# A grouped 3x3 convolution on TensorE: 32-row rests in one block per eight groups, banks that rotate, and the wrapping eight groups' middle four as 64-row products

## The diff under test

There are eight banks in one rotating set: group number i of octet n uses bank (n + i) mod 8, and the accumulator of octet n uses bank (n + 1) mod 8. An octet's first products are now: the rests of the even groups, the rests of the odd groups, then the eight mains; the second products of the octet before follow as one block. The odd rests wait for the combine of the octet two before. In the wrapping octet the rests are 32 rows as elsewhere, and the middle groups 2, 3, 4, 5 have their 128 rows taken as two products of 64 rows each: lower half of one group beside the upper half of another, and then the halves exchanged, behind a semaphore. The work of ScalarE, VectorE and the DMA queue is placed elsewhere in the step, `y_res` has two buffers, and each pass loads 4 sets of rests' weights where it loaded 6.

```diff
-BANKS = 6
+ORDER_WRAPPED = (2, 4, 3, 5, 0, 6, 1, 7)
+BANKS = 8
+OCTETS = 2 * STEPS
 HB = 16
 RING = 7
-RESTS = 6
+RESTS = 4
...
-        hid = [bank(f"d_hid{b}") for b in range(BANKS)]
-        acc = [bank(f"d_acc{o}") for o in range(2)]
+        banks = [bank(f"d_bank{b}") for b in range(BANKS)]
...
+            return p * WPP + o * OCT + order_of(p, o)[pos % OCT]
+
+        def order_of(p, o):
+
+            return ORDER_WRAPPED if 2 * p + o == KT - 1 else ORDER
+
+        def hid(octet, i):
+
+            return banks[(octet + i) % BANKS][:, 0:COLS]
+
+        def acc(octet):
+
+            return banks[(octet + 1) % BANKS]
...
-                engine.wait_ge(second_done, n // 4 - 3)
+                engine.wait_ge(second_done, n // OCT - 1)
...
-                    if pos in (0, 2, 4) and step + 2 < STEPS:
-                        relu_and_hi(step + 2, pos // 2)
-                    if pos in (8, 10):
-                        residual_relu(step, (pos - 8) // 2)
+                    if pos == 0 and step + 2 < STEPS:
+                        relu_and_hi(step + 2, 2)
+                    if pos in (10, 12):
+                        residual_relu(step, (pos - 10) // 2)
...
+                octet = 2 * step + o
+                dve.wait_ge(second_done, octet + 1)
...
+                    if pos == 1 and step + 2 < STEPS:
+                        for t in range(2):
+                            lo(step + 2, t)
+                    if pos == 9:
+                        for o in range(2):
+                            residual_sum(step, o)
                     dve.wait_ge(first_done, n + 1)
                     wait_h_slot(dve, n)
                     k = group_at(step, pos)
-                    nc.vector.tensor_scalar(h[:, n % HB, :], hid[n % BANKS][:, 0:COLS], pv("hid_b")[:, k:k + 1], 0.0,
+                    nc.vector.tensor_scalar(h[:, n % HB, :], hid(n // OCT, n % OCT), pv("hid_b")[:, k:k + 1], 0.0,
                                             ALU.add, ALU.max).then_inc(h_dve, 1)
-                    if pos in (1, 9) and step >= 1:
-                        combine(step - 1, pos // 8)
-                    if pos in (5, 7):
-                        residual_sum(step, (pos - 5) // 2)
-                    if pos in (3, 5, 7) and step + 2 < STEPS:
-                        lo(step + 2, (pos - 3) // 2)
-                    if pos in (11, 13, 15) and step + 3 < STEPS:
-                        window_sum(step + 3, (pos - 11) // 2)
-                    if pos == 11 and p + 1 < PASSES and at in W_AT:
+                    if pos == 3 and step + 2 < STEPS:
+                        lo(step + 2, 2)
+                    if pos in (7, 11, 15) and step + 3 < STEPS:
+                        window_sum(step + 3, (pos - 7) // 4)
+                    if pos == 7 and step >= 1:
+                        combine(step - 1, 1)
+                    if pos == 13 and p + 1 < PASSES and at in W_AT:
                         weights(p + 1, W_AT.index(at))
-            for o in range(2):
-                combine(STEPS - 1, o)
+                    if pos == 15:
+                        combine(step, 0)
+            combine(STEPS - 1, 1)
...
-            def rest_products(step, o, rests):
+            upper, lower = slice(0, P // 2), slice(P // 2, P)
+
+            def rest_products(step, o, odd):
 
                 p, r, _ = place(step)
                 for n, (w, side) in enumerate(((w_hi, v_hi), (w_lo, v_hi), (w_hi, v_lo))):
-                    for j, tile, first, size, index in rests:
+                    for q in range(4):
+                        j, tile = 2 * q + odd, o + (q + 1) % 2
                         dr, dc = SHIFTS[shift_of(p * WPP + o * OCT + j, 2 * p + tile == KT)]
-                        rows = slice(first, first + size)
-                        nc.tensor.matmul(hid_of(step, o, j), w[p % 2][rows, WPP + index, :],
+                        rows = slice(q * QUARTER, (q + 1) * QUARTER)
+                        nc.tensor.matmul(hid(2 * step + o, order_of(p, o).index(j)),
+                                         w[p % 2][rows, WPP + 2 * o + odd, :],
                                          two_rows(side[rows], tile, r + dr, NB + NB * dc), start=n == 0, stop=False)
 
             def main_products(step, o, j):
                 p, r, _ = place(step)
-                wraps = 2 * p + o == KT - 1
-                if j in (0, 1) or wraps and j in (2, 3):
-                    tile = o
-                elif j in (6, 7) or wraps:
-                    tile = o + 1
-                else:
-                    tile = WT + o
-                dr, dc = SHIFTS[shift_of(p * WPP + o * OCT + j, wraps and tile == 2)]
+                tile = o if j in (0, 1) else o + 1 if j in (6, 7) else WT + o
+                dr, dc = SHIFTS[shift_of(p * WPP + o * OCT + j, tile == 2 and p == PASSES - 1)]
                 for n, (w, side) in enumerate(((w_hi, v_hi), (w_lo, v_hi), (w_hi, v_lo))):
-                    ins = nc.tensor.matmul(hid_of(step, o, j), w[p % 2][:, o * OCT + j, :],
+                    ins = nc.tensor.matmul(hid(2 * step + o, order_of(p, o).index(j)), w[p % 2][:, o * OCT + j, :],
                                            two_rows(side, tile, r + dr, NB + NB * dc), start=False, stop=n == 2)
                 ins.then_inc(first_done, 1)
 
-            def first_quad(quad):
-                step, at = divmod(quad, 4)
-                p, o, odd = step // CHUNKS, at // 2, at % 2
-                if at == 0:
+            def half_products(step, o, js, halves, then):
+
+                p, r, _ = place(step)
+                for n, (w, side) in enumerate(((w_hi, v_hi), (w_lo, v_hi), (w_hi, v_lo))):
+                    for j, half in zip(js, halves):
+                        tile = o + 1 if half == upper else o
+                        dr, dc = SHIFTS[shift_of(p * WPP + o * OCT + j, tile == 2)]
+                        ins = nc.tensor.matmul(hid(2 * step + o, order_of(p, o).index(j)), w[p % 2][half, o * OCT + j, :],
+                                               two_rows(side[half], tile, r + dr, NB + NB * dc),
+                                               start=False, stop=n == 2 and then is first_done)
+                        if n == 2:
+                            ins.then_inc(then, 1)
+
+            def wrapped_products(step, o):
+                pairs, count = ((2, 4), (3, 5)), 4 * (step % CHUNKS)
+                for js in pairs:
+                    half_products(step, o, js, (lower, upper), half_done)
+                for n, js in enumerate(pairs):
+                    pe.wait_ge(half_done, count + 2 * n + 2)
+                    half_products(step, o, js, (upper, lower), first_done)
+
+            def first_octet(octet):
+                step, o = divmod(octet, 2)
+                p = step // CHUNKS
+                wraps = 2 * p + o == KT - 1
+                if o == 0:
                     if step % CHUNKS == 0:
                         pe.wait_ge(w_step, 6 * (p + 1))
                     pe.wait_ge(mix_done, 4 * min(step + 2, STEPS))
-                if quad >= 1:
-                    pe.wait_ge(h_act, 2 * quad - 1)
-                    pe.wait_ge(h_dve, 2 * quad - 1)
-                if 2 * p + o == KT - 1:
-                    rest_products(step, o, ((2 + odd, o + 1, 0, 2 * QUARTER, 4 + odd),
-                                            (4 + odd, o, 2 * QUARTER, 2 * QUARTER, 4 + odd)))
-                    rest_products(step, o, ((odd, o + 1, 0, QUARTER, 2 * o + odd),
-                                            (6 + odd, o, 3 * QUARTER, QUARTER, 2 * o + odd)))
+                for odd in range(2):
+                    if octet >= 1:
+                        pe.wait_ge(h_act, 4 * (octet - 1) + (4 if odd or wraps else 3))
+                        pe.wait_ge(h_dve, 4 * (octet - 1) + (4 if odd else 3 if wraps else 2))
+                    if octet >= 2 and odd:
+                        pe.wait_ge(comb_done, octet - 1)
+                    rest_products(step, o, odd)
+                if wraps:
+                    wrapped_products(step, o)
+                    for j in (0, 6, 1, 7):
+                        main_products(step, o, j)
                 else:
-                    rest_products(step, o, [(2 * q + odd, o + (q + 1) % 2, q * QUARTER, QUARTER, 2 * o + odd)
-                                            for q in range(4)])
-                for j in range(odd, OCT, 2):
-                    main_products(step, o, j)
-
-            def second_quad(quad):
-                step, at = divmod(quad, 4)
-                p, o, odd = step // CHUNKS, at // 2, at % 2
-                if at == 0 and step % CHUNKS == 0:
+                    for j in ORDER:
+                        main_products(step, o, j)
+
+            def second_octet(octet):
+                step, o = divmod(octet, 2)
+                p = step // CHUNKS
+                if o == 0 and step % CHUNKS == 0:
                     pe.wait_ge(w_out_in, 16 * (p + 1))
```

(106 more changed lines are left out.)

## The computation

```python
shifts = [x] + [x shifted by (r, c) for r in (-1, 0, 1) for c in (-1, 0, 1) if (r, c) != (0, 0)]
perception = concatenate(shifts, axis=1)               # 9 * 1024 channels
per_g = perception.reshape(b, 64, 9 * 16, h, w)        # group m: 144 channels in a row
hdn = relu(einsum("bmchw,mdc->bmdhw", per_g, w1) + b1) # 144 -> 128 hidden
dx = einsum("bmdhw,mcd->bmchw", hdn, w2) + b2          # 128 -> 16
return x + dx
```

## Where the time went without the edit

| what | before |
|---|---|
| time, median of 3 runs | 3019.96 us (3019.18 to 3025.52) |
| time of the profiled execution | 3025.57 us |
| its span | 3023.8 us |
| TensorE matmuls busy in the span | 2936.1 us (97%) |
| TensorE busy from 1090 to 1560 us (inside layer 1) | 470.00 of 470.00 us, granted clock 1.00 |
| VectorE busy in that stretch | 328.07 us |
| ScalarE busy in that stretch | 257.25 us |
| mains in layer 1 (L1006, three terms) | 5376 matmuls |
| rests in layer 1 (L992) | 5376 matmuls |
| second products (L1043) | 3584 matmuls |

### Its profile

One profiled execution on the slowest core, in us unless ns is written; L12 is line 12 of the kernel. 1 busy time (PEld: TensorE's weight loads), 2 busy tenths in 40 slices (PEclk: granted clock), 3 DMA queues, 4 the chain that ended last, 5 costly groups with the idle time before them and its releaser, 6 DMA issues.

```text
span 3023.8 us, 49807 instructions
## 1 busy us (share of the span) xinstructions
PE 2936.1 (97%) x19040; PEld 2209.1 (73%) x19040; DVE 1846.5 (61%) x2696; ACT 1447.2 (48%) x2333; POOL 625.4 (21%) x521
## 2 busy tenths in 40 slices
PE   8998899998999599999999999999999999999999
PEld 7997799997999466666666666666666666666666
DVE  5544533344555677666667767677676666666664
ACT  4443222222666355555555555555555554455553
POOL 0000322220000122222222222222222222222221
PEclk9999999999999799999999999999999999999999
DMA  6553000000555645444454444445444454444442
GB/s 223 180 194 128 1 1 1 1 0 17 192 194 187 212 154 188 154 161 167 150 187 161 170 166 152 173 152 189 163 157 170 151 173 152 148 147 147 147 147 68
DMA packets 250370, 425.20 MB, mean 141 GB/s; under 512 B 17080, under 2 KB 247480, under 8 KB 250040
## 3 DMA queue, kind: packets, MB, share of 16 engines
q1 hardware_dynamic: 250168, 422.45, 40.3%
HBM read 319.62 MB, written 102.78 MB: 140 GB/s over the span
## 4 chain that ended last, share of the span: by engine, by line
PE 65%; DVE 0%; DMA 0%; POOL 0%; issue 0%; SPq 0%; ACT 0%; POOLq 0%
PE d_hid L1006 39%; PE d_hid L992 14%; PE d_acc L1043 12%; DMA d_y_win<-y_spill 0%; POOL d_v L850 0%; DVE d_v L911 0%; DVE d_w_lo L941 0%; DVE d_y_win L904 0%; DVE d_w_hi L944 0%; DVE d_h L965 0%; DVE d_y_res L919 0%; SPq L761 0%; DVE d_res L929 0%; ACT d_h L888 0%; SPq L800 0%
## 5 line engine op out<-in xcount | busy, mean ns | idle before, releaser
L1006 PE MATMUL d_hid<-d_v,d_w_hi 128*128 128x448 f32 x3584 | 1142.3, 379 | 0.0
L888 ACT ACTIVATE d_h<-d_hid,par 128x448 f32<-128x448 f32 x896 | 566.1, 632 | 937.9 <-PE d_hid L1006 925.5
L965 DVE TENSOR_SCALAR d_h<-d_hid,par 128x448 f32<-128x448 f32 x896 | 612.3, 683 | 633.5 <-PE d_hid L1006 633.2
L1006 PEld LDWEIGHTS d_hid<-d_v,d_w_hi 128*128 128x128 f32 x3584 | 672.8, 188 | 190.6 <-issue 138.8
L850 POOL CAST d_v<-d_v 64x896 fp32r<-64x896 f32 x448 | 499.1, 1114 | 1446.7 <-ACT d_x_win L871 1359.4
L1006 PE MATMUL d_hid<-d_v,d_w_lo 128*128 128x448 f32 x1792 | 656.9, 367 | 0.0
L992 PE MATMUL d_hid<-d_v,d_w_hi 32*128 32x448 f32 (+1 forms) x3584 | 424.7, 415 | 37.7 <-POOL d_v L850 37.2
L992 PEld LDWEIGHTS d_hid<-d_v,d_w_hi 32*128 32x128 f32 (+1 forms) x3584 | 192.9, 182 | 293.7 <-issue 286.3
L1043 PE MATMUL d_acc<-d_h,d_w_out 128*32 128x448 f32 x3584 | 383.0, 545 | 0.0
L1006 PEld LDWEIGHTS d_hid<-d_v,d_w_lo 128*128 128x128 f32 x1792 | 337.6, 188 | 22.0
L911 DVE TENSOR_TENSOR d_v<-d_x_win,d_v 128x448 fp32r<-128x448 f32 x336 | 289.0, 861 | 0.0
(11 more groups left out here) (103 smaller groups left out, 3064.4 us busy)
## 6 DMA issues: line engine op xcount, KB each, us to landing
d_x_win<-x_dram SPq DMA_DIRECT2D x84, 672.0 KB, 4.1
d_y_win<-y_spill SPq DMA_DIRECT2D x84, 672.0 KB, 5.8
y_spill<-c_y SPq DMA_DIRECT2D x28, 1792.0 KB, 6.2
d_x_res<-xr_dram SPq DMA_DIRECT2D x112, 448.0 KB, 5.9
out_dram<-d_res SPq DMA_DIRECT2D x224, 224.0 KB, 4.0
a_x<-x_dram SPq DMA_DIRECT2D x27, 1792.0 KB, 7.0
d_y_res<-y_spill SPq DMA_DIRECT2D x112, 112.0 KB
d_x_win<-x_dram SPq DMA_DIRECT2D x28, 448.0 KB, 3.5
```

Of the source, the lines that this page charges most:

```text
L888: nc.scalar.activation(h[:, n % HB, :], hid[n % BANKS][:, 0:COLS], ACT.Relu, bias=pv("hid_b")[:, k:k + 1]).then_inc(h_act, 1)
L965: nc.vector.tensor_scalar(h[:, n % HB, :], hid[n % BANKS][:, 0:COLS], pv("hid_b")[:, k:k + 1], 0.0, ALU.add, ALU.max).then_inc(h_dve, 1)
L1006: ins = nc.tensor.matmul(hid_of(step, o, j), w[p % 2][:, o * OCT + j, :], two_rows(side, tile, r + dr, NB + NB * dc), start=False, stop=n ...
```

## A guess before measuring

The prediction took layer 1's main loop to be bound by TensorE, busy without a gap from 1090 us on. Its terms, -90 - 40 + 55 = -75 us, gave 2943 us, with 2892 to 2985 us holding it 8 times in 10.

## Measured

The edit saved 1.6% of the run time.

The kernel takes 2972.82 us (median of 4 runs, 2970.17 to 2983.29) where it took 3019.96 us: a ratio of 0.9844, 95% interval [0.9827, 0.9862], or 47 us less.

The account below looks back on a forecast made before the run.

Parts of the forecast that it names:

- four slowed matmuls: Layer 1's octets: matmuls beside 32/128-row changes cost a tenth more; one block of rests fewer saves 0.4 us per octet, 90 us.
- the surplus of the wrapping octet: Wrapping octet: one half's rests take 1.62 us against 0.81 in a plain block; removing 1.6 us in 28 octets saves 45 us.
- a new wait: Odd rests wait for the combine on the bank TensorE just left: 0.2 to 0.3 us per octet, 55 us in all.
- the strongest way to a slower kernel: VectorE's combine starts behind the window sum; wait grows to 0.7 us per octet, 157 us: 3047 us; chance of slower 0.08.

## Looking back

### Why the forecast held, and which term was off

The main cause of the measured 47 us: the wrapping octet, whose four middle groups no longer need rests of 64 rows, went from 10.18 to 8.72 us, 28 times, 41 us. With the new wrapping octet kept and two blocks of rests again in the plain octets, the kernel took 2981.6 us, a ratio of 0.9854 to the kernel before: the gain stays. The merged rests, made in all 224 octets, gave back nearly all that they saved, since TensorE then waits for VectorE's combine to free a bank: a plain octet went from 8.56 to 8.53 us only.

- Said: merging two blocks of rests into one saves four slowed matmuls, 0.4 us per octet, 90 us. Right. In a run whose combine released the bank after reading 64 of its 448 columns, so that TensorE did not wait, a plain octet took 8.17 us against 8.56 before: 0.39 us, 87 us over 224 octets. The Trainium skill, TensorEngine Tiling (Array Packing), section Key Properties, says that changing the tiling mode, and not merely the tile, drains TensorE. The traces agree that a change has its price: 0.30 to 0.31 us between starts where the row count changes, about 0.30 us from the last main to the second products, where the columns of the weights change, and 0.20 us where only the weights do; that it is a drain which takes the tenth, they do not show.
- Said: the surplus of the wrapping octet goes, 45 us less 0.2 us each for the change to 64 rows, 40 us. Right. With that early release a wrapping octet took 8.37 us, 0.20 more than a plain one; 10.18 - 8.37 - 0.39 = 1.42 us, 40 us over 28.
- Said: without a new wait the kernel takes 130 us less. Right: with the early release it took 2897.4 us, where the kernel before took 3030.1 us beside it, 133 us less.
- Said: the odd rests wait for the combine, 0.2 to 0.3 us per octet, 55 us. This is the term that carried the error. Against the early release the octet lost 8.53 - 8.17 = 0.36 us, 80 us over the 222 octets that wait. The wait itself was sized rightly: the forecast had the odd rests begin 0.95 us after the octet's first rest. In the trace they begin at 0.97, where the early release has them at 0.72: 0.25 us, 56 us in all. Two parts of that were off and happened to cancel: the bank was handed on at about 0.94 us, when the first weights are loaded, not at 0.85, and the restart took 0.03 us, not 0.1. The forecast put at nothing what comes behind that start. The second set of odd rests starts 0.28 us after the first, not 0.20, and the first main 0.33 us behind the last set, not 0.31 (medians of 222 octets): 0.10 us more per octet, 23 us in all. It is the same after a longer wait. In a run with the combine delayed by one more VectorE instruction the odd rests begin 0.99 us later than with the early release, and the first main 1.09 us later. Why the first matmuls behind a wait start more slowly was not tested.
- Said as the strongest way to a slower kernel: VectorE comes late to the combine and the wait grows to 0.7 us. It did not happen. The eviction and the window sum were over in time: VectorE stood idle 0.39 us in front of the combine of a plain octet, and 89.3 us in all in front of 216 of the 224, so its margin is about 0.4 us. The price of lateness is real: with the combine delayed by that further instruction, which stood behind the wait for the second products, the kernel took 3157.5 us, slower than the kernel before.

In sum 87 + 40 - 80 = 47 us, where 90 + 40 - 55 = 75 us was forecast. (3020 - 75 is 2945, not the 2943 us named; the 2 us change nothing.) The measured 2972.8 us lies within the range given.

### What to carry to other kernels

When banks are shared to make room for a longer uninterrupted block, write down who reads each bank last and how long before its next writer: here a reader of 0.68 us stood in front of work that only 0.71 us of other work covered, and 0.36 us per octet was lost, 0.25 us of it to the wait and 0.10 us to the slower matmuls behind it. A wait of this size hardly showed in TensorE's busy share (4.6 us of 470 idle); look at the distances between starts, and at a group of matmuls that suddenly merges two blocks into one long row. To test whether a small gap is a wait or a fixed cost, move the release earlier and later and see whether the gap follows.

### What was unexpected of the hardware

- TensorE did not resume at its full rate after a wait: with the combine delayed, the first two sets of odd rests started 0.28 us apart and the mains 0.34 us behind the last set, where the early release shows 0.21 (two steps in 0.42) and 0.31. The extra is 0.10 us behind a wait of 0.25 us as behind one of 0.99 us.
- A VectorE instruction on 64 columns took 0.284 us and one on 384 columns 0.609 us (medians): about 1 ns per column and 0.22 us that do not depend on the columns, as an estimate from these two, of which only the shorter reads the accumulator. So reading a seventh of the accumulator freed the bank only 0.4 us sooner than reading all of it (0.684 us).
- The added instruction of 448 columns on the residual alone took from 0.677 to 1.147 us, the combine behind it always 0.682 to 0.685 us. The trace shows what goes with the longer ones: in each of the 108 that took over 0.8 us a GpSimd instruction ran for about 0.4 us of it or more, and in none of the other 116, which took at most 0.69 us, for more than 0.11 us. The combine, which reads one of its inputs from the accumulator's bank, was spared: in the changed kernel 108 of its 224 ran beside GpSimd for 0.4 us or more and took no more than 0.687 us. No run moved GpSimd's work to prove the cause.
